# One relu of 128x1024 for two tiles in the search for the largest scores

## The chip, the core and the metric

The kernel runs on one core of a Trainium2 chip. The metric is the device time of one execution in microseconds (us). Five engines work side by side and meet only at semaphores: TensorE (PE) multiplies matrices and writes into PSUM, ScalarE (ACT) applies functions to elements, VectorE (DVE) combines and reduces, GpSimd (POOL) and SyncE (SP) do helper work and issue transfers.

## The reference

A layer of 4 x 1024 rows of 128 numbers: a layer norm, then a state-space branch and an attention branch with a mixture of experts behind it, added to the input. The change is in the attention alone, and there in the row maximum of the softmax:

```python
q = qkv[:, :, 0].transpose(0, 2, 1, 3)      # 16 heads of 8 numbers
k = qkv[:, :, 1].transpose(0, 2, 1, 3)
attn = jnp.einsum('bhnd,bhmd->bhnm', q, k) * (1.0 / np.sqrt(DK))
attn = jax.nn.softmax(attn, axis=-1)        # needs the largest score of each row
```

For each batch, head and query there are 1024 scores. The kernel finds the largest of each row ahead of the attention proper and takes it away there.

## The kernel before

Stages run one after the other, with a barrier between them: `project` (norms, projections, the q and k rows written out in bf16 parts), `find_shifts` (the largest score of each row), `main_loop` (attention and state-space scan), `merge`, `route` and `experts`. The change lies in `find_shifts` alone.

`find_shifts` uses max(a, b) = b + relu(a - b). The keys of a head are split into a first and a second half of 512. `project` has left the second half (`k_second`) and the difference first minus second (`k_gap`) in memory. So for each query one product with the difference (`gap`) and one with the second half (`second`) are enough, and the largest score is the maximum over 512 columns of second + relu(gap).

The work is cut into ALL = 512 tiles of 128 queries (8 groups `i` of a batch and half of the heads, 2 slots `g`, 4 heads `h`, 8 query blocks `t`). Each tile n goes through three engines:

- TensorE (L749, L750): a matmul into `gap` and one into `second`, each 128x512 in a PSUM bank of its own. The second one raises `scored`.
- ScalarE (L762): one relu from `gap` into `over` in SBUF, 128x512. It raises `gap_cut`.
- VectorE (L770): the add-and-max, which adds `second` and `over` and keeps the row maximum in a column of `top`. It raises `maxed`. In the trace it shows as a CUSTOM_DVE_ANT_0 and a short read of the accumulator.

There are BUFFERS = 4 of `gap`, `second` and `over`, so tile n takes what tile n - 4 left. TensorE waits at L745 and L746 for the relu and the add-and-max of tile n - 4; ScalarE waits for the scores of tile n and for the add-and-max of tile n - 4 (the buffer `over`); VectorE waits for the relu of tile n. On each engine the order is the order of the code, tile by tile.

The rows of q and k for a slot of 32 tiles (`q_max`, `k_max`) are loaded by SyncE (L717, L718): the load for group i + 1 of a slot is issued when the slot's 32 tiles of group i are scored, while the other slot's 32 tiles are worked on. Ahead of these, the same queue issues loads for `main_loop`. VectorE sets two memsets (L767) ahead of its first tile. Behind the last tile four transposes (L753), a negation (L773) and a split into two bf16 parts (L775, L777) make the shift, which SyncE stores (L734).

The main loop behind the stage has an instruction that the prediction uses for comparison: the exponential at L935, 128x1024 from `score`, which lies across two PSUM banks as well ([128, 2, 512], L799), to SBUF. At L927 stands another exponential, of the decay, from SBUF to PSUM with a scale for each partition.

Of the kernel before, what the change touches and what calls it, by code (L numbers as in the profile page):

```python
# [14 lines left out]
ALU = mybir.AluOpType  # L15
ACT = mybir.ActivationFunctionType
AX = mybir.AxisListType

P = 128
# [36 lines left out]
HALF = 512  # L56
# [40 lines left out]
def allocators(nc, ctx, stage):  # L97
    def sb(name, shape, dt=F32):
        return ctx.enter_context(nc.sbuf_tensor(f"{stage}_{name}", shape, dt))

    def ps(name, shape):
        return ctx.enter_context(nc.psum_tensor(f"{stage}_{name}", shape, F32))

    def sem(name):
        return ctx.enter_context(nc.semaphore(f"{stage}_{name}"))

    return sb, ps, sem
# [543 lines left out]
def load_stacks(eng, scratch, i, g, q_stack, k_stack, loaded, pads_set=None):  # L651

    def load_k(r):
        eng.dma_start(k_stack[r * PARTS * DK:(r + 1) * PARTS * DK],
                      scratch.k[i, g].rearrange("j d h n -> d j (h n)")).then_inc(loaded, 16)

    for r in range(PARTS - 1):
        load_k(r)
    if pads_set is not None:
        eng.wait_ge(pads_set, 2)  # L660
    eng.dma_start(q_stack[0:QKROWS],
                  scratch.q[i, g].rearrange("r d h n -> (r d) (h n)").unsqueeze(1).to_broadcast([PARTS * DK, PARTS, GROUP * SEQ])
                  ).then_inc(loaded, 16)
    load_k(PARTS - 1)
# [5 lines left out]
def load_max(eng, scratch, i, g, q_max, k_max, loaded):  # L670
    base = g * 2 * MAX_ROWS
    for at in (base, base + MAX_ROWS):
        eng.dma_start(q_max[at:at + MAX_ROWS], scratch.q[i, g, 0:MAX_PARTS].rearrange("r d h n -> (r d) (h n)").unsqueeze(1
                      ).to_broadcast([MAX_PARTS * DK, MAX_PARTS, GROUP * SEQ])).then_inc(loaded, 16)
    for r in range(MAX_PARTS):
        rows = slice(base + r * MAX_PARTS * DK, base + (r + 1) * MAX_PARTS * DK)
        eng.dma_start(k_max[rows], scratch.k_second[i, g].rearrange("j d h n -> d j (h n)")).then_inc(loaded, 16)
        rows = slice(MAX_ROWS + rows.start, MAX_ROWS + rows.stop)
        eng.dma_start(k_max[rows], scratch.k_gap[i, g].rearrange("j d h n -> d j (h n)")).then_inc(loaded, 16)
# [6 lines left out]
def find_shifts(nc, io, scratch, loads, ident, q_max, k_max, max_loaded, q_stack, k_stack, stack_loaded):  # L686

    with ExitStack() as ctx:  # L690
        sb, ps, sem = allocators(nc, ctx, "max")
        ROWS = GROUP * TPB
        TILES_I = SLOTS * ROWS
        ALL = ITERS * TILES_I
        BUFFERS = 4
        TURNS = ALL // P
        PAIR = MAX_ROWS
        over = [sb(f"over{n}", [P, HALF]) for n in range(BUFFERS)]
        top = sb("top", [P, ALL])
        minus = sb("minus", [P, TURNS * P])  # L700
        shift = sb("shift", [P, SHIFT_PARTS, TURNS * P], BF16)
        gap = [ps(f"gap{n}", [P, HALF]) for n in range(BUFFERS)]
        second = [ps(f"second{n}", [P, HALF]) for n in range(BUFFERS)]
        pads_set = [sem(f"pads_set{g}") for g in range(SLOTS)]
        scored, gap_cut, maxed = sem("scored"), sem("gap_cut"), sem("maxed")
        turned, negated, hi_done, shift_done, stored = (sem(n) for n in ("turned", "negated", "hi_done", "shift_done", "stored"))
        block = ctx.enter_context(nc.Block())

        @block.gpsimd
        def _(pool):  # L710
            for g in range(SLOTS):
                pool.memset(k_stack[g][64:KROWS], 1.0).then_inc(pads_set[g], 1)

        @block.sync
        def _(sp):
            def next_max(i, g):
                sp.wait_ge(scored, (i - 1) * TILES_I + (g + 1) * ROWS)  # L717
                load_max(sp, scratch, i, g, q_max, k_max, max_loaded[g])  # L718

            for g in range(SLOTS):  # L720
                load_stacks(sp, scratch, 0, g, q_stack[g], k_stack[g], stack_loaded[g], pads_set[g])
            loads.load_d(sp, io)
            loads.load_v(sp, scratch, 0)
            loads.load_bc(sp, scratch, 0)
            for n in range(SPREAD):
                loads.load_dt(sp, scratch, n)
                loads.load_u(sp, scratch, n)
            for i in range(1, ITERS):
                for g in range(SLOTS):
                    next_max(i, g)  # L730
            sp.wait_ge(shift_done, 1)
            rows = scratch.shift.rearrange("s i g (r n) -> (i g r) s n", n=P)
            for part in range(SHIFT_PARTS):
                sp.dma_start(rows[:, part, :].rearrange("(j p) n -> p j n", p=P),  # L734
                             shift[:, part, :].rearrange("p (j n) -> p j n", n=P)).then_inc(stored, 16)
            sp.wait_ge(stored, 16 * SHIFT_PARTS)

        @block.tensor
        def _(pe):
            for n in range(ALL):  # L740
                i, g, h, t = n // TILES_I, n // ROWS % SLOTS, n // TPB % GROUP, n % TPB
                if n % ROWS == 0:
                    pe.wait_ge(max_loaded[g], (i + 1) * 16 * MAX_LOADS)
                if n >= BUFFERS:
                    pe.wait_ge(gap_cut, n - BUFFERS + 1)  # L745
                    pe.wait_ge(maxed, n - BUFFERS + 1)  # L746
                cols = slice(h * SEQ + t * P, h * SEQ + (t + 1) * P)
                own, other = (slice((2 * g + part) * PAIR, (2 * g + part + 1) * PAIR) for part in range(2))
                pe.matmul(gap[n % BUFFERS][:], q_max[other, cols], k_max[other, h, :], start=True, stop=True)  # L749
                pe.matmul(second[n % BUFFERS][:], q_max[own, cols], k_max[own, h, :], start=True, stop=True).then_inc(scored, 1)  # L750
            pe.wait_ge(maxed, ALL)
            for j in range(TURNS):
                mm = pe.transpose(gap[0][:, j * P:(j + 1) * P], top[:, j * P:(j + 1) * P], ident[:])  # L753
            mm.then_inc(turned, 1)

        @block.scalar
        def _(act):
            for n in range(ALL):
                act.wait_ge(scored, n + 1)
                if n >= BUFFERS:  # L760
                    act.wait_ge(maxed, n - BUFFERS + 1)
                act.activation(over[n % BUFFERS][:], gap[n % BUFFERS][:], ACT.Relu).then_inc(gap_cut, 1)  # L762

        @block.vector
        def _(dve):
            for g in range(SLOTS):
                dve.memset(q_stack[g][64:KROWS], 0.0).then_inc(pads_set[g], 1)  # L767
            for n in range(ALL):
                dve.wait_ge(gap_cut, n + 1)
                dve.tensor_tensor_reduce(out=over[n % BUFFERS][:], in0=second[n % BUFFERS][:], in1=over[n % BUFFERS][:], op0=ALU.add, op1=ALU.max,  # L770
                                         scale=1.0, scalar=LEAST, accum_out=top[:, n:n + 1]).then_inc(maxed, 1)
            dve.wait_ge(turned, 1)
            dve.tensor_scalar(minus[:], gap[0][:, 0:TURNS * P], -1.0, None, ALU.mult).then_inc(negated, 1)  # L773
            dve.wait_ge(negated, 1)
            dve.tensor_copy(shift[:, 0, :], minus[:]).then_inc(hi_done, 1)  # L775
            dve.wait_ge(hi_done, 1)
            dve.tensor_tensor(shift[:, 1, :], minus[:], shift[:, 0, :], ALU.subtract).then_inc(shift_done, 1)  # L777
# [809 lines left out]
```

## Time and profile before

| what | us |
|---|---|
| median of 3 runs | 1396.04 (1394.85 to 1397.53) |
| the profiled execution | 1398.43 |
| its span in the profile | 1396.5 |
| first matmul of `find_shifts` | 169.1 |
| start of the last add-and-max | 491.65 |
| first instruction of `main_loop` | 498.5 |

The span counts from the first to the last instruction of the profile; 1.9 us of the profiled execution lie around it. `find_shifts` takes about 329 us of the span, and the change touches only its part from 169.1 to 491.7 us. The whole kernel's shares of busy time mix stages with different limits, so the rows below are those of this stage.

### The profile page before, as it was taken

How to read it: one execution, taken by the hardware profiler on the slowest of the kernel's cores; microseconds unless marked ns; L12 is line 12 of the kernel's file. 1: busy time of each engine (PE TensorE's matmuls, PEld its weight loads, DVE VectorE, ACT ScalarE, POOL GpSimd, SP SyncE). 2: the span in 40 equal slices, each digit the busy share in tenths (PEclk: the TensorE clock that was granted, in tenths of full speed). 3: DMA queues.
4: the chain of work that ended last, by engine and by line, in shares of the span. 5: the costliest groups of instructions: out<-in, count | busy, mean ns of one | idle time of the engine just before them, and what ended most of it. 6: DMA issues, size and time to landing. Idle time of an engine off the chain costs nothing. (4 is left out here: it accounts for less than half of the span.)

```text
span 1396.5 us, 19814 instructions
## 1 busy us (share of the span) xinstructions
PE 1164.0 (83%) x6200; PEld 381.7 (27%) x6201; DVE 1130.6 (81%) x1993; ACT 1047.4 (75%) x1355; POOL 441.6 (32%) x243
## 2 busy tenths in 40 slices
PE   3678398999999979999999989999999986726991
PEld 1333121222222211111111111111111115626991
DVE  5889598999999978989898988989899874932441
ACT  2667398999999969999999999999999980101230
POOL 0011300000000054655455455545554521126034
PEclk9889655555555569999999999999999998857996
DMA  5388892111111046677867568766656419002223
GB/s 169 121 252 263 296 214 67 39 31 46 46 46 31 16 113 154 168 166 173 206 147 184 119 167 196 172 159 143 177 132 170 111 34 283 27 16 91 71 86 98
DMA packets 91867, 181.60 MB, mean 130 GB/s; under 512 B 17952, under 2 KB 50272, under 8 KB 88416
## 3 DMA queue, kind: packets, MB, share of 16 engines
q1 hardware_dynamic: 85568, 174.17, 48.4%
q0 software_dynamic: 2048, 4.20, 1.0%
q10 hardware_dynamic: 4160, 2.10, 0.6%
q8 instruction: 47, 0.77, 0.3%
q14 instruction: 44, 0.36, 0.1%
HBM read 136.91 MB, written 43.52 MB: 129 GB/s over the span
## 5 line engine op out<-in xcount | busy, mean ns | idle before, releaser
L935 ACT ACTIVATE main_prob<-main_score 128x1024 f32<-128x1024 f32 x512 | 489.6, 1037 | 27.6 <-PE main_score L950 27.5
L912 POOL TENSOR_TENSOR main_state<-scan_u,scan_b_rows 128x1024 f32<-128x1024 f32 x128 | 326.6, 2570 | 283.2 <-DMA scan_u<-u 247.1
L950 PE MATMUL main_score<-q_stack,k_stack 96*128 96x512 bf16 x1024 | 290.3, 386 | 57.1 <-ACT main_prob L935 46.4
L762 ACT ACTIVATE max_over<-max_gap 128x512 f32<-128x512 f32 x512 | 305.0, 597 | 30.1 <-PE max_second L750 23.0
L998 DVE TENSOR_TENSOR_SCAN main_state<-main_decay,main_state 128x1024 f32<-128x1024 f32 x128 | 292.1, 2282 | 33.6 <-ACT main_decay L927 29.3
L770 DVE CUSTOM_DVE_ANT_0 max_over<-max_second,max_over 128x512 f32<-128x512 f32 x512 | 313.1, 688 | 5.8 <-ACT max_over L762 5.8
L749 PE MATMUL max_gap<-k_max,q_max 32*128 32x512 bf16 x512 | 295.9, 580 | 24.6 <-PEq L223 13.7
L750 PE MATMUL max_second<-k_max,q_max 32*128 32x512 bf16 x512 | 307.7, 603 | 0.0
L963 PE MATMUL main_head_out<-main_prob,main_v_cols 128*32 128x512 f32 x2048 | 274.5, 608 | 0.6 <-ACT main_prob L935 0.6
L1006 DVE TENSOR_TENSOR main_state<-main_state,scan_c_rows 128x1024 f32<-128x1024 f32 x128 | 250.0, 1953 | 3.3
L950 PEld LDWEIGHTS main_score<-q_stack,k_stack 96*128 96x128 bf16 x1024 | 68.8, 97 | 397.6 <-ACT main_prob L935 301.5
L927 ACT ACTIVATE main_decay<-scan_dt,a_rates 128x1024 f32<-128x1024 f32 x128 | 144.6, 1130 | 10.0 <-DVE main_state L998 9.7
L749 PEld LDWEIGHTS max_gap<-k_max,q_max 32*128 32x128 bf16 x512 | 50.9, 100 | 268.1 <-issue 259.8
L900 POOL MEMSET main_v_cols<- 128x736 f32 x2 | 1.4, 715 | 322.4 <-POOLq L690 322.4
L1456 ACT ACTIVATE moe_act_T<-moe_up 128x512 f32<-128x512 f32 x48 | 28.7, 597 | 90.4 <-PE moe_up L1418 89.1
L963 PEld LDWEIGHTS main_head_out<-main_prob,main_v_cols 128*32 128x32 f32 x2048 | 40.4, 108 | 110.5 <-issue 82.3
L977 PE MATMUL main_scan_out<-main_state,main_pick 128*32 128x512 f32 x512 | 68.2, 604 | 0.0
L396 POOL TENSOR_TENSOR proj_u<-proj_dt,proj_xc 128x1024 f32<-128x1024 f32 x7 | 17.8, 2546 | 139.0 <-DVE proj_dt L622 131.3
L405 PE MATMUL proj_ring<-proj_xnT,proj_w_in 128*128 128x512 f32 x64 | 37.8, 738 | 22.7 <-ACT proj_xnT L471 19.9
L1505 POOL DMA_INDIRECT moe_back<-expert_out,slot x32 | 31.4, 980 | 73.2 <-DMA expert_out<-moe_out 64.0
L1418 PE MATMUL moe_up<-moe_rowsT,moe_w_tile 128*128 128x128 f32 x384 | 52.9, 282 | 0.2 <-DVE moe_rowsT L1470 0.2
L1012 DVE COPY main_head_sum<-main_head_out 128x512 f32<-128x512 f32 x32 | 22.1, 691 | 37.2 <-PE main_head_out L963 37.2
(153 smaller groups left out, 950.3 us busy)
## 6 DMA issues: line engine op xcount, KB each, us to landing
scan_dt<-dt SPq DMA_DIRECT2D x64, 512.0 KB, 4.8
scan_u<-u SPq DMA_DIRECT2D x64, 512.0 KB, 6.6
k_stack<-k_parts SPq DMA_DIRECT2D x48, 192.0 KB
q_stack<-q_parts SPq DMA_DIRECT2D x16, 576.0 KB
q_max<-q_parts SPq DMA_DIRECT2D x32, 256.0 KB
zgate<-proj_zg SPq DMA_DIRECT2D x8, 512.0 KB, 4.8
xconv<-proj_xc SPq DMA_DIRECT2D x8, 512.0 KB, 5.2
dt<-proj_dt SPq DMA_DIRECT2D x8, 512.0 KB, 4.5
```

The costliest lines, as they stand in the source:

```text
L749: pe.matmul(gap[n % BUFFERS][:], q_max[other, cols], k_max[other, h, :], start=True, stop=True)
L750: pe.matmul(second[n % BUFFERS][:], q_max[own, cols], k_max[own, h, :], start=True, stop=True).then_inc(scored, 1)
L762: act.activation(over[n % BUFFERS][:], gap[n % BUFFERS][:], ACT.Relu).then_inc(gap_cut, 1)
L770: dve.tensor_tensor_reduce(out=over[n % BUFFERS][:], in0=second[n % BUFFERS][:], in1=over[n % BUFFERS][:], op0=ALU.add, op1=ALU.max, scale ...
L912: pool.tensor_tensor(state[n % RING][:], u[m % SPREAD][:], b_rows[i // HALVES % 2][:, h, :], ALU.mult).then_inc(ub_done, 1)
L927: act.activation(decay[:], dt[m % SPREAD][:], ACT.Exp, scale=a_rates[:, h, col:col + 1]).then_inc(decay_done, 1)
L935: act.activation(prob[step % PROBS][:, x % 2 * 2:x % 2 * 2 + 2, :], score[x % 2][:], ACT.Exp, scale=SCALE).then_inc(exp_done, 1)
L950: mm = pe.matmul(score[x % 2][:, k, :], k_stack[g][:, h * SEQ + m * P:h * SEQ + (m + 1) * P], q_stack[g][:, h * SEQ + c * HALF:h * SEQ + ( ...
L963: mm = pe.matmul(head_out[h * VCOL:(h + 1) * VCOL, :], v_cols[g][:, m, h, :], prob[step % PROBS][:, h, :], start=m == 0, stop=m == TPB - 1)
L977: mm = pe.matmul(scan_out[row:row + 32, :], pick[:, at:at + 32], state[(2 * y + k) % RING][:, c * HALF:(c + 1) * HALF], start=r == 0, stop ...
L998: dve.tensor_tensor_scan(h[:], decay[:], h[:], 0.0, ALU.mult, ALU.add).then_inc(scan_done, 1)
L1006: dve.tensor_tensor(h[:], h[:], c_rows[n // (HALVES * TILES_I) % 2][:, half, :], ALU.mult).then_inc(hc_done, 1)
```

## The change

Two tiles now share one `gap` and one `over`: there are two of each, [128, 2, 512], in place of four of [128, 512]. A `gap` lies across two PSUM banks. `second` keeps its four banks. ScalarE runs 256 relus of 128x1024, each over the differences of tiles 2y and 2y + 1, and waits for the scores of both. TensorE waits for the relu of a pair at the even tile, and for the add-and-max of tile n - 4 at each tile as before. VectorE still does one add-and-max for each tile, on its half of `over`, and waits for the pair's relu. The transposes and the negation behind the last tile read and write the first half of `gap0`.

```diff
-        over = [sb(f"over{n}", [P, HALF]) for n in range(BUFFERS)]
+        over = [sb(f"over{n}", [P, 2, HALF]) for n in range(BUFFERS // 2)]
...
-        gap = [ps(f"gap{n}", [P, HALF]) for n in range(BUFFERS)]
+        gap = [ps(f"gap{n}", [P, 2, HALF]) for n in range(BUFFERS // 2)]
...
                 if n >= BUFFERS:
-                    pe.wait_ge(gap_cut, n - BUFFERS + 1)
+                    if n % 2 == 0:
+                        pe.wait_ge(gap_cut, (n - BUFFERS) // 2 + 1)
                     pe.wait_ge(maxed, n - BUFFERS + 1)
...
-                pe.matmul(gap[n % BUFFERS][:], q_max[other, cols], k_max[other, h, :], start=True, stop=True)
+                pe.matmul(gap[n // 2 % 2][:, n % 2, :], q_max[other, cols], k_max[other, h, :], start=True, stop=True)
...
-            for n in range(ALL):
-                act.wait_ge(scored, n + 1)
-                if n >= BUFFERS:
-                    act.wait_ge(maxed, n - BUFFERS + 1)
-                act.activation(over[n % BUFFERS][:], gap[n % BUFFERS][:], ACT.Relu).then_inc(gap_cut, 1)
+            for y in range(ALL // 2):
+                act.wait_ge(scored, 2 * y + 2)
+                if y >= 2:
+                    act.wait_ge(maxed, 2 * y - 2)
+                act.activation(over[y % 2][:], gap[y % 2][:], ACT.Relu).then_inc(gap_cut, 1)
...
-                dve.wait_ge(gap_cut, n + 1)
-                dve.tensor_tensor_reduce(out=over[n % BUFFERS][:], in0=second[n % BUFFERS][:], in1=over[n % BUFFERS][:], op0=ALU.add, op1=ALU.max,
+                dve.wait_ge(gap_cut, n // 2 + 1)
+                mine = over[n // 2 % 2][:, n % 2, :]
+                dve.tensor_tensor_reduce(out=mine, in0=second[n % BUFFERS][:], in1=mine, op0=ALU.add, op1=ALU.max,
```

On ScalarE, at the start of the stage, these stand in a row before, one for each tile (the names are the buffers with their numbers, and behind "waits" stand the semaphores):

```order
L762 ACTIVATE max_over0<-max_gap0 128x512 [waits max_scored]
L762 ACTIVATE max_over1<-max_gap1 128x512 [waits max_scored]
L762 ACTIVATE max_over2<-max_gap2 128x512 [waits max_scored]
L762 ACTIVATE max_over3<-max_gap3 128x512 [waits max_scored]
L762 ACTIVATE max_over0<-max_gap0 128x512 [waits max_maxed,max_scored]
L762 ACTIVATE max_over1<-max_gap1 128x512 [waits max_maxed,max_scored]
```

And with the change, in the same place, one for each two tiles:

```order
L763 ACTIVATE max_over0<-max_gap0 128x1024 [waits max_scored]
L763 ACTIVATE max_over1<-max_gap1 128x1024 [waits max_scored]
L763 ACTIVATE max_over0<-max_gap0 128x1024 [waits max_maxed,max_scored]
L763 ACTIVATE max_over1<-max_gap1 128x1024 [waits max_maxed,max_scored]
L763 ACTIVATE max_over0<-max_gap0 128x1024 [waits max_maxed,max_scored]
```

The third relu now stands for tiles 4 and 5 and takes the buffers of tiles 0 and 1.

On TensorE, tiles 4 to 6 stand so before, each first matmul with both waits:

```order
L749 MATMUL max_gap0<-k_max,q_max 128x512 [waits max_maxed,max_gap_cut]
L750 MATMUL max_second0<-k_max,q_max 128x512
L749 MATMUL max_gap1<-k_max,q_max 128x512 [waits max_maxed,max_gap_cut]
L750 MATMUL max_second1<-k_max,q_max 128x512
L749 MATMUL max_gap2<-k_max,q_max 128x512 [waits max_maxed,max_gap_cut]
```

And with the change:

```order
L750 MATMUL max_gap0<-k_max,q_max 128x512 [waits max_maxed,max_gap_cut]
L751 MATMUL max_second0<-k_max,q_max 128x512
L750 MATMUL max_gap0<-k_max,q_max 128x512 [waits max_maxed]
L751 MATMUL max_second1<-k_max,q_max 128x512
L750 MATMUL max_gap1<-k_max,q_max 128x512 [waits max_maxed,max_gap_cut]
```

The matmuls keep their order; the odd tile of a pair writes the same `gap` as the even one and waits for `maxed` alone.

## Rows read from the trace of the kernel before

**Rows 1.** Busy time by stretches: us, busy (instructions) by engine, clock, DMA share.

```profile
core 0: us, PE busy (x) PEld busy (x) DVE busy (x) ACT busy (x) POOL busy (x), PEclk, DMA share, GB/s
...
200.00:204.00 4.00, 3.98 (x15) 0.92 (x14) 4.00 (x13) 3.90 (x8) 0.00 (x0) 0.50 1.04 257
...
240.00:280.00 40.00, 39.86 (x134) 8.71 (x132) 40.00 (x131) 39.07 (x67) 0.00 (x0) 0.50 0.18 41
...
400.00:440.00 40.00, 39.85 (x134) 8.67 (x132) 40.00 (x133) 39.07 (x67) 0.00 (x0) 0.50 0.17 40
```

**Rows 2.** The page's costliest groups: line, operation, count, busy us, mean ns, idle before.

```profile
L762 ACT ACTIVATE max_over<-max_gap 128x512 f32<-128x512 f32 x512 | 305.0, 597 | 30.1 <-PE max_second L750 23.0
...
L770 DVE CUSTOM_DVE_ANT_0 max_over<-max_second,max_over 128x512 f32<-128x512 f32 x512 | 313.1, 688 | 5.8 <-ACT max_over L762 5.8
```

**Rows 3.** Timeline, the stage's start: start us, duration us, engine, line, operation, idle before.

```profile
169.14 0.60 PE L750 MATMUL max_second<-k_max,q_max 32*128 32x512 bf16 x1
...
169.78 2.06 ACT L762 ACTIVATE max_over<-max_gap 128x512 f32<-128x512 f32 x4 [13.61 <-PE max_second L750]
...
170.39 0.63 PE L750 MATMUL max_second<-k_max,q_max 32*128 32x512 bf16 x1
171.72 1.76 DVE L767 MEMSET q_stack<- 32x2048 uint32 x1 [0.38 <-issue]
...
173.51 0.69 DVE L770 CUSTOM_DVE_ANT_0 max_over<-max_second,max_over 128x512 f32<-128x512 f32 x1
...
174.13 0.69 DVE L770 CUSTOM_DVE_ANT_0 max_over<-max_second,max_over 128x512 f32<-128x512 f32 x1
...
174.37 0.60 PE L750 MATMUL max_second<-k_max,q_max 32*128 32x512 bf16 x1
...
174.74 0.69 DVE L770 CUSTOM_DVE_ANT_0 max_over<-max_second,max_over 128x512 f32<-128x512 f32 x1
...
175.01 5.48 ACT L762 ACTIVATE max_over<-max_gap 128x512 f32<-128x512 f32 x9 [3.16 <-PE max_second L750]
...
175.35 0.69 DVE L770 CUSTOM_DVE_ANT_0 max_over<-max_second,max_over 128x512 f32<-128x512 f32 x1
```

**Rows 4.** Timeline at tile 64, where the stage waits for a load.

```profile
217.20 0.60 PE L749 MATMUL max_gap<-k_max,q_max 32*128 32x512 bf16 x1 [6.18 <-DMA k_max<-k_gap_parts]
...
217.21 0.60 PE L750 MATMUL max_second<-k_max,q_max 32*128 32x512 bf16 x1
...
217.85 10.66 ACT L762 ACTIVATE max_over<-max_gap 128x512 f32<-128x512 f32 x18 [6.19 <-PE max_second L750]
...
218.48 0.69 DVE L770 CUSTOM_DVE_ANT_0 max_over<-max_second,max_over 128x512 f32<-128x512 f32 x1 [5.77 <-ACT max_over L762]
...
219.33 0.60 PE L750 MATMUL max_second<-k_max,q_max 32*128 32x512 bf16 x1
```

**Rows 5.** Timeline, the stage's end: ScalarE's last relus, and the last add-and-max.

```profile
484.58 6.71 ACT L762 ACTIVATE max_over<-max_gap 128x512 f32<-128x512 f32 x11
...
491.65 0.69 DVE L770 CUSTOM_DVE_ANT_0 max_over<-max_second,max_over 128x512 f32<-128x512 f32 x1
```

**Rows 6.** Timeline in the middle of the stage.

```profile
300.37 0.69 DVE L770 CUSTOM_DVE_ANT_0 max_over<-max_second,max_over 128x512 f32<-128x512 f32 x1
...
301.22 0.60 PE L750 MATMUL max_second<-k_max,q_max 32*128 32x512 bf16 x1
```

**Rows 7.** Groups of ScalarE by shape: columns as in rows 2.

```profile
L935 ACT ACTIVATE main_prob<-main_score 128x1024 f32<-128x1024 f32 x512 | 489.6, 1037 | 27.6 <-PE main_score L950 27.5
...
L927 ACT ACTIVATE main_decay<-scan_dt,a_rates 128x1024 f32<-128x1024 f32 x128 | 144.6, 1130 | 10.0 <-DVE main_state L998 9.7
```

**Rows 8.** The exponential's line: count, shortest/median/longest ns, first and last start.

```profile
L935 ACT ACTIVATE main_prob<-main_score x512: 1002/1033/1072, 501.7 to 1145.9; 128x1024 f32<-128x1024 f32 x171
```

**Rows 9.** Timeline of SyncE's queue: the load for tile 64.

```profile
191.50 1.83 SPq L673 DMA_DIRECT2D q_max<-q_parts  x2
```

More of the change, by code:

```diff
@@ L752, in _ @@
             for j in range(TURNS):
-                mm = pe.transpose(gap[0][:, j * P:(j + 1) * P], top[:, j * P:(j + 1) * P], ident[:])
+                mm = pe.transpose(gap[0][:, 0, j * P:(j + 1) * P], top[:, j * P:(j + 1) * P], ident[:])
             mm.then_inc(turned, 1)
@@ L768, in _ @@
             for n in range(ALL):
-                dve.wait_ge(gap_cut, n + 1)
-                dve.tensor_tensor_reduce(out=over[n % BUFFERS][:], in0=second[n % BUFFERS][:], in1=over[n % BUFFERS][:], op0=ALU.add, op1=ALU.max,
+                dve.wait_ge(gap_cut, n // 2 + 1)
+                mine = over[n // 2 % 2][:, n % 2, :]
+                dve.tensor_tensor_reduce(out=mine, in0=second[n % BUFFERS][:], in1=mine, op0=ALU.add, op1=ALU.max,
                                          scale=1.0, scalar=LEAST, accum_out=top[:, n:n + 1]).then_inc(maxed, 1)
             dve.wait_ge(turned, 1)
-            dve.tensor_scalar(minus[:], gap[0][:, 0:TURNS * P], -1.0, None, ALU.mult).then_inc(negated, 1)
+            dve.tensor_scalar(minus[:], gap[0][:, 0, 0:TURNS * P], -1.0, None, ALU.mult).then_inc(negated, 1)
             dve.wait_ge(negated, 1)
```

## The prediction, made before the changed kernel ran

> **What bounds the kernel now.** I read the page first, then the stage of the change by stretches, and then instruction by instruction at its start, at its one DMA wait, in its middle and at its end. The reader should look for one thing: which engine is never idle in this stage, and how much room the others have behind it. The change sits in one stage, which searches the largest score of each query row: 512 tiles of 128 queries by 512 differences, each with two matmuls, one relu on ScalarE and one add-and-max on VectorE. In the table by stretches VectorE is busy for the whole of each quiet stretch (40.00 of 40.00 us), ScalarE for 39.07, TensorE for some 39.85, and the granted TensorE clock is 0.50, the lower level of 1.2 GHz [rows 1]. The mean durations mislead here: an add-and-max lasts 688 ns and a relu 597 ns [rows 2], but successive instructions of VectorE overlap. The first four add-and-maxes start at 173.51, 174.13, 174.74 and 175.35, about 0.61 us apart, although their relus had all ended by 171.84 (169.78 + 2.06) [rows 3]: the step is VectorE's own, and neither ScalarE nor TensorE sets it. From tile 64 at 218.48 us to tile 511 at 491.65 [rows 4, 5] there are 447 steps, so one is 273.17 / 447 = 0.611 us. ScalarE alone could go faster: its first four relus take 2.06 us together [rows 3], so their starts are (2.06 - 0.597) / 3 = 0.49 us apart.
>
> **Why VectorE is never idle now.** Tile n+4 takes the buffers of tile n, so its matmuls wait for the add-and-max of tile n. I follow that loop by its legs. From the start of an add-and-max to the start of the second matmul that it frees: 0.86, 0.85 and 0.85 us in three places (173.51 to 174.37, 218.48 to 219.33, 300.37 to 301.22) [rows 3, 4, 6]. From that matmul's start to the relu's: 0.64 us, three times (169.14 to 169.78, 174.37 to 175.01, 217.21 to 217.85) [rows 3, 4]. The relu: 0.597 [rows 2]. From its end to a VectorE that stands waiting: 217.85 + 0.597 = 218.447 to 218.48, 0.03 us [rows 4]. The sum is 0.85 + 0.64 + 0.597 + 0.03 = 2.12 us, against the four VectorE steps, 4 x 0.611 = 2.444 us, in which the tile has to come round. So the path has 2.444 - 2.117 = 0.327 us of slack. The last tile shows it: its relu ends at 491.29 (484.58 + 6.71) and its add-and-max starts at 491.65, 0.36 us later [rows 5]. This slack is the cover under which everything except VectorE is hidden.
>
> **The change, part by part.** It removes 512 relus of 128x512 and adds 256 of 128x1024. The nearest row for the new one is the exponential of the main loop, 128x1024, also from a pair of PSUM banks to SBUF and also f32: 1037 ns [rows 7]. Its shortest is 1002 ns and its longest 1072 [rows 8]. On ScalarE that takes away 2 x 0.597 - 1.037 = 0.157 us for each pair, 40 us in all. It buys nothing: ScalarE's work was hidden behind VectorE.
>
> What it adds is on the path. First, the relu of a pair can start only when both its tiles are scored. Its second tile takes the place of the second tile of two pairs earlier, so it can be scored only after that tile's add-and-max. Second, that relu must run its whole 1.037 us before VectorE gets even the first tile of the pair. Third, VectorE must do the first tile (0.611 us) before it comes to the second, and only the second frees the next round. The buffers still hold four tiles, but now in two pieces. The new loop, from one second tile of a pair to the second tile two pairs later, is 0.85 + 0.64 + 1.037 + 0.03 + 0.611 = 3.168 us. It again covers four tiles, for which VectorE needs 2.444 us. The slack of 0.33 us turns into a shortfall of 0.724 us for each four tiles: 0.440 from the longer relu, 0.611 from the wait behind the pair's first tile, less the 0.327 that was spare. So VectorE does two pairs back to back and then waits for ScalarE.
>
> No other loop is longer. ScalarE has two relus in 3.168 us, 2.07 us of work. TensorE's new wait for the earlier relu at each even tile ends before the wait for VectorE beside it, since VectorE has already used what that relu wrote. Behind TensorE's wait for the odd tile stand only the later tiles' matmuls; behind ScalarE's wait for it stand only later relus. The add-and-max keeps its shape, and the transposes and the shift that follow the last tile keep theirs; edits of names and slices cost nothing.
>
> **The sum.** VectorE starts tile 0 at 173.51 us, held until then by two memsets [rows 3], by which time the first two pairs are cut: the second matmul of tile 3 starts at 170.39 us [rows 3], so the second pair is scored by 170.39 + 0.64 = 171.03, and both relus have ended by about 172.3. Tile 3 starts at 173.51 + 3 x 0.611 = 175.34. Tile 511 is 127 loops later: 175.34 + 127 x 3.168 = 577.7 us, against 491.65 before [rows 5]: **+86.0 us**. In this difference the one DMA wait of the stage is already given back. Before, tile 64 started on TensorE at 217.20 us, when its load had landed, and VectorE lost some 5.8 us there [rows 4]. The load is issued by the sync engine once tile 31 is scored, at 191.50 us [rows 9], and lands behind a backlog: the DMA engines were full at 200 to 204 us (1.04) [rows 1]. With the change tile 31, which follows the add-and-max of tile 27, comes some 4.4 us later (175.34 + 6 x 3.168 = 194.35 in place of 173.51 + 27 x 0.611 = 190.0), so the load lands at 221.6 at the latest. Tile 64 is not due on TensorE until tile 60's add-and-max frees its buffers: that starts at 174.12 + 14 x 3.168 + 2.557 = 221.0 (tile 57, then the four legs up to tile 60), and the matmul 0.85 later, at 221.9. The 5.8 us vanish. That is 127 x 0.724 = 92 less 5.8, the same 86 up to rounding. Later loads have more room, as 32 tiles now take 25 us in place of 20.
>
> The profiled execution took 1398.43 us with a span of 1396.5, and 1.9 us around it. With 86.0 it becomes 1482.5 of span and 1484.4 in all. That execution lies 2.4 us above the median of 1396.04, so for the median I take 1396.04 + 86.0 = **1482 us**. The main loop after the stage starts 86 us later with all its loads long there, so nothing behind gives time back.
>
> **Unknown sizes.** The wide relu has no row of its own. From below I bound it by the shortest exponential, 1.002 us [rows 8]: 127 x 0.035 = 4 us less, 1478. From above, by the exponential of the decay, 128x1024 with an operand for each partition, 1.130 us [rows 7]: 12 us more, 1494; if it were two narrow relus end to end, 1.194, 20 more, 1502. I take 1.037, since that row has the same shape, source and destination. The other legs are read to 0.01 us each, three of them: 0.03 x 127 = 4 us either way. The forecast's own range is 1474 to 1490.
>
> **Rivals.**
> (1) Not slower: two pairs are enough cover, VectorE stays never idle, and the time stays at 1396. This would be decided at a loop of 2.444 us, and the legs would have to be 0.72 us shorter than read. For it speaks that four tiles are in flight as before and that the path had slack; against it, that the slack is half of what is needed and that the relu alone grows by 0.44. A gain below 1396 would need ScalarE to set the step, and the first four add-and-maxes speak against that. Chance 0.05, of which 0.01 is for faster.
> The Trainium skill ("Perfetto Trace Analysis", Identifying Performance Opportunities) says that a kernel gains by work on the most-contended engine, the one of highest occupancy. Taken alone, that rule points to this rival, as VectorE's instructions stay as they are; it would give 1396. The same section names a repeating gap on the engine that should be full as a sign of too little buffer space, which is what the forecast expects; the trace before shows no such gap.
> (2) The wide relu is dearer, 1.07 to 1.19 us, say because it crosses banks: 1486 to 1502. The exponential crosses the same border in 1.037. Chance 0.08.
> (3) TensorE's clock rises to the upper level of 2.4 GHz, and 512 columns take 0.21 us less: 127 x 0.21 = 27 us off, 1455. Against it: in this stage the granted clock was 0.50 in each stretch that I read, with TensorE waiting between tiles, and the change makes it wait more. Chance 0.04.
> (4) The change does less or more than it says: the instruction order shows 128x1024 relus, so I leave 0.03 for an unseen cost, above 1500.
>
> **How the numbers follow.** The forecast has 0.80, at 1474 to 1490. The range of 1473 to 1496 takes in its bounds and the lower half of rival 2, and leaves out less than 0.2. A measurement of this kernel can tell a change of about 0.2%, 2.8 us: faster 0.01, same 0.04, slower 0.95.
>
> **What would show it.** In the changed profile: VectorE busy for about 80% of the quiet stretches (2.444 and an end of some 0.08, in 3.168), 32 of 40 us; waits of VectorE for the relu, some 127 of about 0.64 us, near 81 us in sum; ScalarE at 2 x 1.037 / 3.168, 65%; relus of 1.04 us; add-and-maxes in runs of four at 0.611; the clock still at 0.50; no DMA wait before tile 64. It is wrong if VectorE stays full, or if the loop from second tile to second tile is far from 3.17 us.

## The result: 5.3% slower, and less slow than forecast

The changed kernel takes 1470.87 us (median of 4 runs, 1469.41 to 1471.30) against 1396.69 before: a ratio of 1.053, with a 95% interval of 1.051 to 1.054, and 74.2 us more. The direction and the mechanism came as forecast. The size did not: 1482 was predicted, and the time lies 2 us below the lower end of 1473.

The stage holds all of it. VectorE's first, fourth and last add-and-max in the timeline of the changed kernel (start us, duration, engine, line, operation):

```profile
174.13 0.69 DVE L772 CUSTOM_DVE_ANT_0 max_over<-max_second,max_over 128x512 f32<-128x512 f32 x1
...
175.97 0.69 DVE L772 CUSTOM_DVE_ANT_0 max_over<-max_second,max_over 128x512 f32<-128x512 f32 x1
...
566.28 0.69 DVE L772 CUSTOM_DVE_ANT_0 max_over<-max_second,max_over 128x512 f32<-128x512 f32 x1
```

The last one starts 74.6 us later than in [rows 5]. Of this 0.6 us lies ahead of the stage, since the first one starts at 174.13 where [rows 3] has 173.51; the stage itself is 74.0 us longer. From tile 3 to tile 511 there are 127 loops of four tiles: (566.28 - 175.97) / 127 = 3.073 us each, where 3.168 was forecast and where VectorE's own four steps take 2.444.

The table by stretches answers to [rows 1]:

```profile
240.00:280.00 40.00, 29.35 (x108) 6.07 (x106) 33.03 (x105) 26.60 (x26) 0.00 (x0) 0.50 0.18 40
...
400.00:440.00 40.00, 29.37 (x106) 6.05 (x104) 33.03 (x105) 26.60 (x26) 0.00 (x0) 0.50 0.09 20
```

VectorE (the third number of busy time) is down from 40.00 to 33.03, ScalarE from 39.07 to 26.60, TensorE from 39.86 to 29.35, and the clock is still 0.50. No engine is full now, as it would be with a chain that goes round through all three. Who waits is in the table of waits (who, for whom, us in all, times, longest) from 168 to 580 us:

```profile
ACT max_over L763 <- PE max_second L751: 146.7, 255, 13.7
...
DVE max_over L772 <- ACT max_over L763: 68.1, 127, 0.5
```

VectorE waits 127 times for a relu, once in each loop, 0.54 us each time. The page's groups and the line of the relu (count, shortest/median/longest ns) answer to [rows 2] and [rows 8]:

```profile
L772 DVE CUSTOM_DVE_ANT_0 max_over<-max_second,max_over 128x512 f32<-128x512 f32 x512 | 323.7, 688 | 68.1 <-ACT max_over L763 68.1
L763 ACT ACTIVATE max_over<-max_gap 128x1024 f32<-128x1024 f32 x256 | 261.8, 1023 | 146.7 <-PE max_second L751 146.7
```

```profile
L763 ACT ACTIVATE max_over<-max_gap x256: 1018/1023/1024, 170.8 to 564.6; 128x1024 f32<-128x1024 f32 x128
```

ScalarE's busy time fell from 305.0 to 261.8 us, as the wide relu promised, and none of it reached the time. One loop in the middle of the stage, by its legs:

```profile
300.13 0.69 DVE L772 CUSTOM_DVE_ANT_0 max_over<-max_second,max_over 128x512 f32<-128x512 f32 x1 [0.54 <-ACT max_over L763]
...
300.75 0.69 DVE L772 CUSTOM_DVE_ANT_0 max_over<-max_second,max_over 128x512 f32<-128x512 f32 x1
300.95 0.10 PEld L750 LDWEIGHTS max_gap<-k_max,q_max 32*128 32x128 bf16 x1 [1.19 <-ACT max_over L763]
...
300.98 0.60 PE L751 MATMUL max_second<-k_max,q_max 32*128 32x512 bf16 x1
...
301.50 0.10 PEld L750 LDWEIGHTS max_gap<-k_max,q_max 32*128 32x128 bf16 x1 [0.42 <-DVE max_top L772]
...
301.50 0.60 PE L751 MATMUL max_second<-k_max,q_max 32*128 32x512 bf16 x1
...
302.15 1.02 ACT L763 ACTIVATE max_over<-max_gap 128x1024 f32<-128x1024 f32 x1 [0.82 <-PE max_second L751]
...
303.20 0.69 DVE L772 CUSTOM_DVE_ANT_0 max_over<-max_second,max_over 128x512 f32<-128x512 f32 x1 [0.54 <-ACT max_over L763]
...
303.82 0.69 DVE L772 CUSTOM_DVE_ANT_0 max_over<-max_second,max_over 128x512 f32<-128x512 f32 x1
```

The odd tile starts on VectorE at 300.75 and frees its buffers; the matmul that takes them starts at 301.50 (0.75 us); the relu at 302.15 (0.65); it lasts 1.023; VectorE takes the even tile at 303.20 (0.03) and the odd one at 303.82 (0.62). That is the loop of 3.07. The even tile shows the other number: from 300.13 to 300.98 it is 0.85 us, as in [rows 3, 4, 6]. So there are two values for the same leg in one kernel. The forecast had the larger one at the place where the smaller one holds, and what makes the difference was the first question for the experiments.

### The profile page after: what moved, and what is told of

Same layout as the page of the kernel before. It is cut to its first block and busy times, and to the rows that moved or that the text cites. A ratio compares the mean times of both kernels' runs of the same rounds, so it can differ in the third digit from the quotient of the medians.

```text
span 1469.3 us, 19050 instructions
## 1 busy us (share of the span) xinstructions
PE 1140.6 (78%) x6200; PEld 374.3 (25%) x6201; DVE 1140.8 (78%) x1993; ACT 1003.8 (68%) x1099; POOL 441.3 (30%) x243
## 5 line engine op out<-in xcount | busy, mean ns | idle before, releaser
L750 PE MATMUL max_gap<-k_max,q_max 32*128 32x512 bf16 x512 | 287.9, 593 | 119.9 <-DVE max_top L772 93.9
L772 DVE CUSTOM_DVE_ANT_0 max_over<-max_second,max_over 128x512 f32<-128x512 f32 x512 | 323.7, 688 | 68.1 <-ACT max_over L763 68.1
L763 ACT ACTIVATE max_over<-max_gap 128x1024 f32<-128x1024 f32 x256 | 261.8, 1023 | 146.7 <-PE max_second L751 146.7
L751 PE MATMUL max_second<-k_max,q_max 32*128 32x512 bf16 x512 | 286.8, 602 | 0.0
L1429 PE MATMUL moe_down<-w,moe_act_T 128*128 x384 | 52.0, 278 | 0.1
```

Source lines behind the costliest of these rows:

```text
L750: pe.matmul(gap[n // 2 % 2][:, n % 2, :], q_max[other, cols], k_max[other, h, :], start=True, stop=True)
L763: act.activation(over[y % 2][:], gap[y % 2][:], ACT.Relu).then_inc(gap_cut, 1)
L772: dve.tensor_tensor_reduce(out=mine, in0=second[n % BUFFERS][:], in1=mine, op0=ALU.add, op1=ALU.max, scale=1.0, scalar=LEAST, accum_out=to ...
```

## The experiments

Each set of runs has its own runs of the kernel before: 1396.69 us beside the changed kernel, 1395.88 and 1395.83 in the two sets below.

| run | us | ratio to before (95%) |
|---|---|---|
| both waits at each tile | 1479.39 | 1.060 (1.057 to 1.062) |
| both waits, order swapped | 1471.20 | 1.054 (1.052 to 1.055) |
| one wait at each tile | 1470.62 | 1.053 (1.052 to 1.055) |
| kernel before, one wait at each tile | 1395.92 | 1.000 (0.998 to 1.001) |
| two narrow relus for a pair | 1419.91 | 1.017 (1.014 to 1.019) |
| gap matmuls ahead, four pair buffers | 1398.10 | 1.002 (1.001 to 1.003) |
| gap matmuls ahead, two pair buffers | 1401.71 | 1.004 (1.002 to 1.005) |
| kernel before, scan loads later | 1390.67 | 0.996 (0.994 to 0.997) |

### Why the odd tile's leg is shorter

At the odd tile the change leaves one wait where the even tile has two. Put the second one back:

```diff
                 if n >= BUFFERS:
-                    if n % 2 == 0:
-                        pe.wait_ge(gap_cut, (n - BUFFERS) // 2 + 1)
+                    pe.wait_ge(gap_cut, (n - BUFFERS) // 2 + 1)
                     pe.wait_ge(maxed, n - BUFFERS + 1)
```

> The changed kernel, with the wait for the earlier relu put back at the odd tile of each pair too, so that every first matmul has two waits, as before the change. The wait itself is always met early. Theory A (the leg from an add-and-max to the matmul that it frees is 0.85 us where the matmul has two waits and 0.75 where it has one): the odd tile's leg goes back to 0.85, the loop from 3.07 to 3.17 us, 127 x 0.10 = 13 us more, about 1483.5. Theory B (the leg is short because the tile is the second of its pair, whatever it waits for): 1471 as it is.

Measured: 1479.39 us, 8.5 above the changed kernel. One loop in its timeline:

```profile
300.19 0.69 DVE L771 CUSTOM_DVE_ANT_0 max_over<-max_second,max_over 128x512 f32<-128x512 f32 x1 [0.62 <-ACT max_over L762]
...
300.80 0.69 DVE L771 CUSTOM_DVE_ANT_0 max_over<-max_second,max_over 128x512 f32<-128x512 f32 x1
...
301.61 0.10 PEld L749 LDWEIGHTS max_gap<-k_max,q_max 32*128 32x128 bf16 x1 [0.48 <-ACT max_over L762]
...
301.65 0.60 PE L750 MATMUL max_second<-k_max,q_max 32*128 32x512 bf16 x1
...
303.35 0.69 DVE L771 CUSTOM_DVE_ANT_0 max_over<-max_second,max_over 128x512 f32<-128x512 f32 x1 [0.62 <-ACT max_over L762]
```

The odd tile that started on VectorE at 300.80 is followed by its matmul at 301.65: 0.85 us again. The pairs for which VectorE had to wait start at 300.19 and 303.35, 3.16 us apart, so the loop is 0.09 us longer, and 127 x 0.09 = 11 us is to be expected of it: theory A holds against theory B. The first and the last start of VectorE's group show it for the whole stage:

```profile
L771 DVE CUSTOM_DVE_ANT_0 max_over<-max_second,max_over x512: 684/686/693, 173.8 to 576.9; 128x512 f32<-128x512 f32 x171
```

From 173.8 to 576.9 it is 403 us, and in the changed kernel 392 (174.13 to 566.28). The median of the whole kernel shows 9 of those 11 us (8.5, and 9.3 if each is taken against its own runs of before), and the forecast of 1483.5 was 4 us too high. What lies behind the last add-and-max differs between the profiled runs, from 900.3 to 904.9 us, so no cause is claimed for the 2 us.

The same, with the two waits in the other order in the program:

```diff
-                    if n % 2 == 0:
-                        pe.wait_ge(gap_cut, (n - BUFFERS) // 2 + 1)
                     pe.wait_ge(maxed, n - BUFFERS + 1)
+                    pe.wait_ge(gap_cut, (n - BUFFERS) // 2 + 1)
```

> As the run with two waits at each tile, with the two waits in the other order in the program: first the one for the add-and-max, then the one for the earlier relu. Theory A1 (the number of waits sets the leg): odd leg 0.85, loop 3.16, 1479. Theory A2 (the place sets it: of two waits the first or the last is met ahead of the weight load, and only one of the two places delays it): odd leg 0.75, loop 3.07, 1471.

Measured: 1471.20 us, the time of the changed kernel. An odd tile and what it frees, in its timeline:

```profile
299.93 0.69 DVE L771 CUSTOM_DVE_ANT_0 max_over<-max_second,max_over 128x512 f32<-128x512 f32 x1
...
300.67 0.10 PEld L749 LDWEIGHTS max_gap<-k_max,q_max 32*128 32x128 bf16 x1 [0.51 <-DVE max_top L771]
...
300.68 0.60 PE L750 MATMUL max_second<-k_max,q_max 32*128 32x512 bf16 x1
```

From 299.93 to 300.68 it is 0.75 us, with two waits. So theory A needs a correction: it is not the number of waits that costs the 0.1 us but which of them stands last.

The trace shows where the two waits went. TensorE's records include semaphore instructions, which only wait and are not counted as busy. These are the ones of the stage, with their count, their length in ns and their first and last start: in the run with two waits at each tile, in the changed kernel, and with the order swapped.

```profile
L746 PEldq EVENT_SEMAPHORE  x508: 51/51/51, 174.6 to 574.4; - x170
...
L747 PEldq EVENT_SEMAPHORE  x254: 51/51/51, 174.9 to 563.3; - x127
...
L746 PEldq EVENT_SEMAPHORE  x508: 51/51/741, 171.1 to 562.5; - x170
```

There is one for each tile that has both waits (from tile 4 on), 508 or 254, and it stands at the line of the wait that is last in the program: the add-and-max's in the first two, the relu's in the third. The weight load behind it carries the other wait, as its record shows. The Trainium skill ("Perfetto Trace Analysis", Identifying Dependency Chains) says that an instruction which waits for several engines may get a separate wait instruction ahead of it. This trace agrees, with these 508 and 254.

So the wait that is met last costs more when it lies on the separate instruction. In the changed kernel's records `maxed` is raised 0.71 us after the start of an add-and-max, at even and odd tiles. At the even tile the semaphore instruction starts 28 ns behind that, and the weight load 77 ns behind the start of the semaphore instruction. At the odd tile the weight load itself waits, and starts 43 ns behind the rise: 62 ns less. Another 30 ns are that the matmul into `second` follows the start of the weight load by 37 ns at the even tile and by 7 at the odd one; why, no run here shows.

The wait for the relu left out at the even tile too:

```diff
-                    if n % 2 == 0:
-                        pe.wait_ge(gap_cut, (n - BUFFERS) // 2 + 1)
```

> The changed kernel, without TensorE's wait for the earlier relu at the even tile (the add-and-max of the same tile comes after that relu): one wait on each first matmul. Theory: the even tile's leg falls from 0.85 to 0.75 us too, but the loop runs over the odd tiles, so the time stays at 1471. Rival (the even tile is on the path): 0.10 x 127 = 13 us less, 1458.

Measured: 1470.62 us, no change. The even tile's leg did fall: one that starts on VectorE at 300.67 is followed by its matmul at 301.43, 0.76 us. The loop runs over the odd tiles, and a shorter leg at the even ones buys nothing.

And the wait for the relu left out of the kernel before:

```diff
                 if n >= BUFFERS:
-                    pe.wait_ge(gap_cut, n - BUFFERS + 1)
                     pe.wait_ge(maxed, n - BUFFERS + 1)
```

> The kernel before, without TensorE's wait for the relu (the add-and-max of the same tile comes after that relu, so its wait covers it): one wait on each first matmul. Theory A: the leg from an add-and-max to the second matmul falls from 0.85 to 0.75 us at every tile, the time stays at 1396.7, since VectorE sets the step; the slack of the path grows to 0.43. Theory B: the leg stays at 0.85.

Measured: 1395.92 us, no change. In its timeline the tile that starts on VectorE at 300.20 is followed by its matmul at 300.96, 0.76 us, in place of the 0.85 of [rows 6]:

```profile
300.20 0.70 DVE L769 CUSTOM_DVE_ANT_0 max_over<-max_second,max_over 128x512 f32<-128x512 f32 x1
...
300.96 0.60 PE L749 MATMUL max_second<-k_max,q_max 32*128 32x512 bf16 x1
```

The shorter leg is in the trace and not in the time, since before the change there is slack on that path. The value of a leg only counts where the path has none.

### What the loop is made of

The relu of a pair cut in two halves, both still behind the scores of both tiles:

```diff
-                    pe.wait_ge(gap_cut, (n - BUFFERS) // 2 + 1)
+                    pe.wait_ge(gap_cut, n - BUFFERS + 2)
...
-                act.activation(over[y % 2][:], gap[y % 2][:], ACT.Relu).then_inc(gap_cut, 1)
+                for part in range(2):
+                    act.activation(over[y % 2][:, part, :], gap[y % 2][:, part, :], ACT.Relu).then_inc(gap_cut, 1)
...
-                dve.wait_ge(gap_cut, n // 2 + 1)
+                dve.wait_ge(gap_cut, n + 1)
```

> The changed kernel with two relus of 128x512 in place of the one of 128x1024, still both behind the scores of both tiles; VectorE waits for each half by itself. Theory of the loop: 0.75 + 0.65 + 0.597 + 0.03 + 0.61 = 2.64 us for four tiles, 0.19 more than VectorE's 2.45: tile 511 at 176.0 + 127 x 2.64 = 511 us, some 20 us later than before and up to 4 more for the wait for the load of tile 64, 1417 to 1421. Rival (the loss comes from the length of the wide relu alone): 1397. Rival (it comes from waiting for both tiles alone): 1471.

Measured: 1419.91 us, between the two rivals and in the forecast of 1417 to 1421. VectorE starts a pair at 299.81 and the pair two later at 302.45, a loop of 2.64 us, and it is busy for 38.48 of 40 us, by the table by stretches:

```profile
240.00:280.00 40.00, 34.13 (x122) 6.98 (x120) 38.48 (x123) 32.89 (x62) 0.00 (x0) 0.50 0.17 40
```

So the loss has two parts. Waiting for both tiles, with the pair's first tile ahead of the second on VectorE, costs 24 us (1419.91 against 1395.88). The length of the wide relu costs the other 51 (1470.87 against 1419.91): 127 loops of 0.43 us are 54, less the 4.4 us that this run still waits at tile 64.

### Taking the relu out of the loop

The relu needs the `gap` matmuls alone, and these need only the earlier relu of the same buffer. In the changed kernel they stand behind the wait for the add-and-max all the same, since `gap` and `second` are issued together. This run does the gap matmuls of the next pair ahead of the second matmuls of this one, with the relu behind a semaphore of its own and four pair buffers `over` in SBUF. `gaps(y)` issues both gap matmuls of pair y behind the relu of pair y - 2 and raises `gapped`:

```diff
+            gaps(0)
+            for y in range(ALL // 2):
+                if y + 1 < ALL // 2:
+                    gaps(y + 1)
+                for n in (2 * y, 2 * y + 1):
+                    if n >= BUFFERS:
+                        pe.wait_ge(maxed, n - BUFFERS + 1)
...
+                    pe.matmul(second[n % BUFFERS][:], q_max[own, cols], k_max[own, h, :], start=True, stop=True).then_inc(scored, 1)
...
-                act.wait_ge(scored, 2 * y + 2)
-                if y >= 2:
-                    act.wait_ge(maxed, 2 * y - 2)
+                act.wait_ge(gapped, y + 1)
+                if y >= OVERS:
+                    act.wait_ge(maxed, 2 * (y - OVERS + 1))
...
                 dve.wait_ge(gap_cut, n // 2 + 1)
+                dve.wait_ge(scored, n + 1)
```

> Wide relus as in the changed kernel, but TensorE does the two gap matmuls of the next pair ahead of the second matmuls of this one, behind the relu of that gap buffer only; the relu waits for the gap matmuls and for one of four pair buffers in SBUF in place of two; VectorE waits for the relu and for its second matmul. So the relu is out of the loop, which is 0.75 or 0.85 + 0.65 + 0.03 + 0.61 at most, under VectorE's 2.45 us for four tiles. Theory of the loop: VectorE is full again, 1396 to 1399 (the wait for the load of tile 64 comes back, a little longer). Rival (a wide relu slows VectorE or TensorE while it runs): VectorE's step is over 0.62 us, the time well over 1400.

Measured: 1398.10 us. With wide relus of 1.02 us, VectorE is full again, in the table by stretches:

```profile
240.00:280.00 40.00, 39.71 (x134) 7.71 (x132) 40.00 (x133) 33.43 (x34) 0.00 (x0) 0.50 0.18 43
```

This shows the mechanism from the other side: the wide relu slows nobody while it runs (VectorE's step is 0.611 us here too), and only its place in the loop costs time. ScalarE needs 33.43 us where it needed 39.07, and the kernel is still not faster than before, as VectorE's 0.611 us per tile is untouched. Where the 2.2 us over the kernel before come from is not shown: the wait at tile 64 is 7.2 us in place of 5.8, but it is 7.1 in the run of the kernel before with one wait too, which took 1395.92.

The same with `over` back at two pairs (`OVERS = 2`):

> As the run with the gap matmuls ahead, but with two pair buffers of the relu's output in SBUF, as in the changed kernel, in place of four. Then the relu of a pair waits for the add-and-max of the pair two earlier, and the loop is add-and-max to relu (about 0.75, as to a matmul with one wait) + 1.023 + 0.03 + 0.61 = 2.41 us for four tiles, just under VectorE's 2.45. If so the order of the matmuls alone does it, and the time is 1398 to 1406. Rival (the further buffers did it): about 1471.

Measured: 1401.71 us. So it is the order of the matmuls, with the waits that go with it, that brings back most of it, not buffers: with exactly the PSUM and SBUF of the changed kernel, 69 of the 74 us are gone. VectorE is busy for 39.53 of 40 us, and one loop looks like this:

```profile
300.78 0.69 DVE L787 CUSTOM_DVE_ANT_0 max_over<-max_second,max_over 128x512 f32<-128x512 f32 x1
...
301.57 1.02 ACT L777 ACTIVATE max_over<-max_gap 128x1024 f32<-128x1024 f32 x1 [0.20 <-DVE max_top L787]
...
302.64 0.69 DVE L787 CUSTOM_DVE_ANT_0 max_over<-max_second,max_over 128x512 f32<-128x512 f32 x1
...
303.25 0.69 DVE L787 CUSTOM_DVE_ANT_0 max_over<-max_second,max_over 128x512 f32<-128x512 f32 x1
```

The time is in the forecast of 1398 to 1406, but the loop is not as forecast. The relu that waits for the add-and-max of 300.78 starts 0.79 us behind it, not 0.75, and the loop of 2.47 us (300.78 to 303.25) lies just above VectorE's four steps of 2.444 and not just under them. So the last few us come from the relu's wait for `over`.

### A version faster than both

The changed kernel had no wait at tile 64, because it came there later. The kernel before can get rid of the same wait with a load that lands earlier. In the sync engine's queue the first loads of the scan, issued from 182.43 us on, stood ahead of the load of tile 64 at 191.50 [rows 9]; here they are issued behind the loads of group 1, from 215.10 us on, and the load of tile 64 goes out at 191.47:

```diff
-            for n in range(SPREAD):
-                loads.load_dt(sp, scratch, n)
-                loads.load_u(sp, scratch, n)
             for i in range(1, ITERS):
                 for g in range(SLOTS):
                     next_max(i, g)
+                if i == 1:
+                    for n in range(SPREAD):
+                        loads.load_dt(sp, scratch, n)
+                        loads.load_u(sp, scratch, n)
```

> The kernel before, with the six loads of the scan's first rows (L726, L727), which stand ahead of the load of tile 64 in the sync engine's queue, issued behind the loads of group 1. The changed kernel lost the 5.8 us wait at tile 64 because it came there later; this takes it from the kernel before by an earlier load. Theory: tile 64's load lands before 211 us, the wait goes, 1390. Rival (the backlog is not those loads, or a later load of the stage then comes late): 1396 or more.

Measured: 1390.67 us, a ratio of 0.996 (0.994 to 0.997), 5.2 us less. At 200 to 204 us, where the DMA engines had been full (1.04 in [rows 1]), their share is 0.20, and in the waits of the stage VectorE has no entry for a relu any more. The stretch, and VectorE's group with its first and last start:

```profile
200.00:204.00 4.00, 3.98 (x14) 0.89 (x14) 4.00 (x13) 3.90 (x8) 0.00 (x0) 0.50 0.20 52
```

```profile
L771 DVE CUSTOM_DVE_ANT_0 max_over<-max_second,max_over x512: 685/686/692, 173.5 to 485.8; 128x512 f32<-128x512 f32 x171
```

From 173.5 to 485.8 there are 511 steps of 0.611 us: the stage is now at VectorE's own pace from end to end.

## Why the prediction was wrong, step by step

- **VectorE sets the pace before, and ScalarE's 40 us are hidden.** Right. ScalarE became 43 us less busy and the time did not fall; with the relu out of the loop VectorE goes at 0.611 us with wide relus too.
- **The loop from second tile to second tile replaces VectorE as the bound.** Right in its form: 127 waits of VectorE, once in each four tiles, add-and-maxes in runs of four, all engines partly idle. The run with narrow relus separates its two new parts, and both are there.
- **The legs of that loop.** Here the prediction failed, in the term "0.85" of 0.85 + 0.64 + 1.037 + 0.03 + 0.611. It was read three times with the same value, always at tiles where TensorE has two waits with the add-and-max's at the end. At the odd tile of a pair the change leaves a single wait, and there the leg is 0.75. That is 127 x 0.10 = 12.7 us too much. The wide relu took 1.023 in place of 1.037, another 1.8; the other legs measured 0.02 more in all, which gives back 2 to 3. The measured sum is 0.75 + 0.65 + 1.023 + 0.03 + 0.62 = 3.07, and the stage is 74.0 us longer where 86.0 was forecast. The waits of VectorE show the same 0.10: 0.54 us each and 68.1 in sum, where 0.64 and 81 were forecast. What makes the leg shorter is that the odd tile's only wait lies on the weight load, with no semaphore instruction ahead of it. With the second wait put back the time is 1479.39, inside the range.
- **The range.** It bounded the relu from both sides, from 1.002 to 1.194, and the leg to the matmul only by how finely it was read (0.01). The section on the change shows the odd tile with one wait in place of two; the working says nothing of what the missing wait could gain, and took the leg as it was at tiles with two. It should have had a bound on that side.
- **The DMA wait of 5.8 us vanishes.** Right. No wait for a load is left in the stage, and the load that answers to [rows 9] is issued 4.3 us later, as worked out:

```profile
195.80 1.21 SPq L673 DMA_DIRECT2D q_max<-q_parts  x2
```

- **The clock stays at 0.50.** Right, in each stretch read.
- **The rest of the kernel gives nothing back.** Nearly: the main loop begins at 573.1 in place of 498.5, 74.6 later, and the span grew by 72.8. The other 1.8 us lie behind the stage, in code that is the same; the runs of the kernel before differ by as much among themselves, and no cause is claimed.
- **The rival of no change.** It would have needed a loop of 2.444 us. By the rule of the most-contended engine in the Trainium skill ("Perfetto Trace Analysis", Identifying Performance Opportunities) the time would have stayed at 1396; the trace disagrees, since a bound can also be a chain in which no engine is full. The other sentence of that section, on a repeating gap as a sign of too little buffer space, met the sight (127 gaps of 0.54 us) but not the whole cause: with the same buffers and another order of the matmuls 69 us of it went.

## What to carry to other kernels

When several small instructions are merged into a wide one, write down the loop through the buffers before and after: the wide one waits for all its inputs, holds back the first of its users for its whole length, and the pieces in flight become fewer and larger, so slack of a third of a microsecond is soon gone. An instruction of an engine that is not the bound can be made cheaper without any gain, and its place in the loop can cost 5%. Look for the matmul that stands behind a wait that it does not need: here the order, with the waits that go with it, was worth 69 us. And take the length of a leg from a place with the same waits in the same order, or give it a bound for that.

## What was not expected of the hardware

Of two waits in front of a matmul, the order in the program matters. The last one became a semaphore instruction of its own ahead of the weight load, and the first lay on the weight load (508 such instructions with two waits at each tile, 254 in the changed kernel). With the wait that is met last at the end, the matmul starts 0.85 us after the start of the add-and-max that frees it; with it in front, or alone, 0.75 to 0.77. That held in the changed kernel, in four of its variants, in the kernel before and in its run with one wait. It costs nothing while the path has slack (1395.92 against 1395.88) and 8 to 9 us where it has none (1479.39 against 1471.20).
